# Four more expert groups with a split down projection, and the low part of the down weights made two steps later

## The edit

`SPLIT_DOWN` goes from 9 to 13, so that the down projections of groups 9 to 12 are split too: nine one-pass matmuls each in place of three fp32 ones, with a high copy of the down weights on ScalarE, and a low part of the down weights and one of the hidden columns on VectorE. VectorE makes the low down weights of group n-2 in step n, right behind the weighing, where it made those of group n at the end of step n.

```diff
-SPLIT_DOWN = 9
+SPLIT_DOWN = 13
@@ VectorE's loop over the groups
             for n in range(EG + 1):
                 if 1 <= n <= EG:
                     weigh(n - 1)
+                if EARLY <= n - 2 < SPLIT_DOWN:
+                    low_down(n - 2)
                 if EARLY <= n + 3 < EG:
                     low(n + 3, GATE)
                 if LAG_T <= n < SPLIT_DOWN + LAG_T:
                     ht_low(n - LAG_T)
                 if EARLY <= n + 3 < EG:
                     low(n + 3, UP)
-                if EARLY <= n < SPLIT_DOWN:
-                    low_down(n)
                 if EG // 2 <= n < EG // 2 + CLAMP_STEPS:
                     clamp_gate(1, n - EG // 2)
```

## What the kernel has to compute

```python
h = _layernorm(x) * (1 + cb) + sb
router_logits = h @ gate_w
routing_weights, selected = jax.lax.top_k(router_logits, 8)
routing_weights = softmax(routing_weights)
gate = ragged_dot(hidden_sorted, gate_proj_w, group_sizes)   # 256 -> 96, fp32
up   = ragged_dot(hidden_sorted, up_proj_w, group_sizes)     # 256 -> 96
down = ragged_dot(silu(gate) * up, down_proj_w, group_sizes) # 96 -> 256
x = x + gb * sum(down * routing_weights)
```

## The kernel as it stood

| | before |
|---|---|
| median of 3 runs (lowest to highest) | 161.68 us (161.62 to 161.77) |
| profiled execution: its time | 161.73 us |
| profiled execution: span of the slowest core | 160.2 us |
| TensorE busy | 153.1 us (96%) |
| VectorE busy | 96.4 us (60%) |
| ScalarE busy | 90.4 us (56%) |
| GpSimd busy | 62.8 us (39%) |
| chain that ended last | TensorE 91%, DMA 4%, VectorE 1% |
| VectorE busy from 105 to 140 us | 35.0 of 35 us |
| ScalarE busy from 130 to 140 us | 6.51 of 10 us |
| TensorE's granted clock from 85 us on | 1.00 |

### One profiled run, no edit

The page is one execution under the profiler, slowest core; times in us unless marked ns, Lnnn a source line. Parts: engine busy times, 40 slices in busy tenths (PEclk is TensorE's granted clock), DMA queues, the critical chain, the costliest instruction groups (busy, mean ns, idle before and its releaser), DMA issues.

```text
span 160.2 us, 3227 instructions; the slowest of 8 cores (155.7 to 160.2 us)
## 1 busy us (share of the span) xinstructions
PE 153.1 (96%) x949; PEld 140.9 (88%) x949; DVE 96.4 (60%) x218; ACT 90.4 (56%) x160; POOL 62.8 (39%) x48
## 2 busy tenths in 40 slices
PE   6499999999999999999999999999999999999991
PEld 6499989888898888988898897999999999999980
DVE  1235544793236812478249946499999999973302
ACT  3401756478656678566778112797888757622220
POOL 1111046559999679999999301000000000000000
PEclk9956999999999999999999999999999999999999
DMA  4899989999995000399995005999999200000000
GB/s 66 243 319 346 253 285 307 301 330 317 330 323 242 4 2 0 115 290 285 297 323 232 5 4 133 311 266 304 346 341 393 79 0 0 0 4 0 0 0 33
DMA packets 8048, 29.76 MB, mean 186 GB/s; under 512 B 992, under 2 KB 1504, under 8 KB 7520
## 3 DMA queue, kind: packets, MB, share of 16 engines
q1 hardware_dynamic: 7744, 29.30, 57.1%
q10 hardware_dynamic: 288, 0.26, 0.8%
HBM read 29.43 MB, written 0.13 MB: 185 GB/s over the span
## 4 chain that ended last, share of the span: by engine, by line
PE 91%; DMA 4%; DVE 1%; issue 1%; POOLq 0%; ACTq 0%; DVEq 0%
PE bank L1145 7%; PE bank L1154 7%; PE bank L1146 7%; PE bank L1187 6%; PE bank L922 5%; PE bank L892 5%; PE bank L890 5%; PE bank L938 5%; PE bank L891 5%; PE bank L988 5%; PE bank L989 5%; PE bank L995 5%; PE bank L969 4%; DMA wmod_scale_a<-wmod 4%; PE bank L1011 3%; PE bank L1167 3%
## 5 line engine op out<-in xcount | busy, mean ns | idle before, releaser
L658 DVE TENSOR_TENSOR gu_lo<-gu,we_hi 128x768 fp32r<-128x768 f32 x24 | 26.3, 1108 | 0.0
L517 ACT ACTIVATE we_hi<-gu 128x768 fp32r<-128x768 f32 x32 | 25.3, 846 | 0.0
L1145 PE MATMUL bank<-we_hi,h_hi 128*128 128x384 f32 x64 | 23.3, 364 | 0.0
L1146 PE MATMUL bank<-gu_lo,h_hi 128*128 128x384 f32 x64 | 21.5, 336 | 0.0
L849 DVE SCALAR_TENSOR_TENSOR hidden<-bank,kept,silu_g 128x96 f32<-128x96 f32 x64 | 15.8, 316 | 7.7 <-PE bank L1154 6.4
L383 POOL TENSOR_TENSOR probs<-probs,row_inv 128x512 f32<-128x512 f32 x16 | 16.4, 1041 | 4.8 <-DVE row_inv L684 4.8
L1154 PE MATMUL bank<-we_hi,h_lo 128*128 128x384 f32 x64 | 16.5, 338 | 0.0
L472 ACT ACTIVATE probs<-bank,neg_max 128x512 f32<-128x512 f32 x16 | 11.0, 688 | 7.4 <-DVE neg_max L679 7.4
L688 DVE TENSOR_TENSOR pt_lo<-bank,pt_hi 128x512 fp32r<-128x512 f32 x16 | 10.7, 687 | 7.3 <-ACT pt_hi L480 7.2
L405 POOL TENSOR_TENSOR gu_lo<-gu,we_hi 128x768 fp32r<-128x768 f32 x8 | 14.5, 1835 | 0.0
L890 PE MATMUL bank<-keys_hi,qk_hi 128*128 128x512 f32 x32 | 13.8, 431 | 0.0
(11 more groups left out here) (128 smaller groups left out, 338.2 us busy)
## 6 DMA issues: line engine op xcount, KB each, us to landing
gu<-experts SPq DMA_DIRECT2D x16, 768.0 KB, 12.9
down<-experts SPq DMA_DIRECT2D x16, 384.0 KB, 13.5
wqk<-wqk SPq DMA_DIRECT2D x8, 512.0 KB, 9.5
wvo<-wvo SPq DMA_DIRECT2D x4, 1024.0 KB, 7.0
wmod_b<-wmod SPq DMA_DIRECT2D x1, 768.0 KB, 10.3
wmod_shift_a<-wmod SPq DMA_DIRECT2D x1, 256.0 KB, 6.2
wmod_scale_a<-wmod ACTq DMA_DIRECT2D x1, 256.0 KB, 6.4
x_rest<-x SPq DMA_DIRECT2D x1, 256.0 KB, 6.7
```

The lines of the kernel that those rows point to most:

```text
L517: nc.scalar.activation(we_hi[n % EARLY][:, part, :], gu[n % PLACES][:, part, :], ACT.Copy).then_inc(we_hi_done[part], 1)
L658: nc.vector.tensor_tensor(gu_lo[n % PLACES][:, part, :], gu[n % PLACES][:, part, :], we_hi[n % EARLY][:, part, :].bitcast(F32), ALU.subtra ...
L1145: nc.tensor.matmul(bank_cols, h2_hi[:, c, :], we_hi[n % EARLY][:, part, cols], start=(c == 0), stop=False)
L1146: nc.tensor.matmul(bank_cols, h2_hi[:, c, :], gu_lo[n % PLACES][:, part, cols], start=False, stop=False)
```

## Forecast, written ahead of the run

TensorE was taken to bound the expert stage: 0.44 us saved by the projections of groups 11 and 12, less 0.1 us of later transposes, gave 0.3 to 0.4 us. So 161.68 - 0.35 = 161.3 us, range 160.85 to 161.8.

## Measured

The kernel now needs 0.77% more time.

| | before | after |
|---|---|---|
| median of 22 runs each (lowest to highest) | 161.63 us (159.48 to 181.23) | 162.49 us (161.01 to 163.96) |
| ratio after / before, 95% interval | | 1.0077 (1.0047 to 1.0107) |
| profiled execution: its time | 161.73 us | 163.06 us |
| profiled execution: longest span of the eight cores | 160.2 us | 160.4 us |
| time less longest span | 1.5 us | 2.7 us |

The kernel became slower, by 0.8% with an interval of 0.5% to 1.1%; 161.3 us was forecast, and the range ended at 161.8. The ratio goes by the fast executions of each kernel alone, so it isn't the quotient of the two medians, which are over all 22 (1.0053).

The account below looks back on a forecast made before the run.

Parts of the forecast that it names:

- Four split down projections: TensorE, expert stage: splitting groups 9 to 12 takes about 0.22 us each, some 0.9 us in all, off its path.
- ScalarE has room for four more copies: ScalarE, expert stage: it gets four more copies and waits for TensorE in those steps anyway; no cost was given.
- VectorE's extra work makes it late: VectorE, up to group 12's weighing: 2.64 us more low parts; the weighing begins about 144.9 us, before 142.00, ends 145.9.
- The wait of 0.25 us for group 4's hidden copy: VectorE, running ahead once two low parts leave steps 5 and 6: waits an estimated 0.25 us for that unready copy.
- The transposes of group 12: TensorE, expert stage: could begin at 145.4 us, wait some 0.5 to 0.6 us, begin about 0.1 us later than before.
- Only the projections of groups 11 and 12: TensorE, behind group 12's transposes: 0.22 us saved each, 0.44 - 0.1 = 0.3 to 0.4 us won.
- The strongest way to the other side: VectorE regains half of 1.74 us; group 12's weighing another 0.9 us later, 162.2 us; slower by over 0.2%: chance 0.13.
- What the change does to the stage, it does to the time of the kernel: Whole kernel: the expert stage's gain was taken straight off the time, 161.68 - 0.35 = 161.3 us.

## Afterwards

### Why the prediction was wrong

The measured outcome, 162.49 us against 161.63, ratio 1.0077 (1.0047 to 1.0107), has two causes: some 1.2 us are lost behind the last instruction of the kernel, and 0.2 us in the expert stage, from VectorE's reciprocal of the kept sum to its last scaling (55.50 us instead of 55.31).

**The main one lies behind the last instruction.** The change makes TensorE's instruction stream 32 instructions longer (12 matmuls and 12 weight loads by the profile's counts of 949 and 961, and 8 waits by the source). The time less the longest span, that is what an execution takes outside its slowest core's instructions, was 1.49 to 1.62 us in all 55 executions of kernels with the shorter stream for which spans are known (of the 22 executions before in the result, one). For the changed kernel it was 1.74 to 3.36 us, median 2.75, in the 22 executions of the result: some 1.2 us more. On two other chips its median was 1.88 and 2.45 us, 0.3 and 0.9 us more than for the kernel before beside it. With 32 waits added behind TensorE's last matmul in the kernel before, and nothing else, it was 1.62 to 3.00 us (6 executions) with the expert stage unchanged at 55.3 us; with 20 waits added to VectorE's stream in the same way it stayed at 1.53 to 1.60 us. So the length of TensorE's stream is shown to lengthen the end, by as much as in the changed kernel on the same chip (1.67 to 3.05 us); a longer stream of ScalarE, which the changed kernel has too, was not tried by itself. What goes with it is a further block of instructions on queue 8, fetched 0.9 to 2.4 us after the core's last instruction: on one to five cores of eight in each of the seven profiled executions with a longer TensorE stream, on no core in the four with the shorter one. That this fetch itself is the time lost is argued and not shown. For it: in the profiled execution after, the core with the longest span fetched 2.2 us behind its last instruction, and the time less that span was 2.66 us. Against a simple link: with the 32 waits the longest core fetched too, 1.0 us behind, and it was 1.62 us; in the other five only shorter cores fetched late, with 1.51 to 1.96 us. Open is why only some cores fetch late, why so much later in one kernel than in another, and what a late fetch costs.

The two parts add up to 0.19 + 1.2 = 1.4 us, the ratio says 1.24 us (0.0077 x 161.63) with an interval of 0.8 to 1.7. The change of the medians over all executions, 0.86 us, is smaller; why is not shown.

The prediction, point by point:

- *Four split down projections take 0.22 us each, some 0.9 us, off TensorE's path.* Right. With the extra low parts of the down weights cut to 8 of 768 columns the stage took 54.40 us instead of 55.31: 0.91 us.
- *ScalarE has room for four more copies.* Right: no row has TensorE or VectorE newly waiting for them, and the kernel with those short low parts shows the whole gain with all four copies in place.
- *VectorE's extra work makes it late: its weighing of group 12's hidden columns, which TensorE then transposes, begins at about 144.9 us instead of 142.00 and ends at 145.9.* Right in kind and nearly in size: 145.10 and 146.10, of which 0.05 is that core's later start of the stage. The wait of 0.25 us for group 4's hidden copy came too, with 0.29.
- *The transposes of group 12 then wait 0.5 to 0.6 us and begin 0.1 us later than before.* This is the step in the stage that failed. TensorE waited twice, 0.52 us ahead of the transposes of group 11 and 0.56 us ahead of those of group 12, 1.08 us in all, and the latter began 0.66 us later than before. The term that was all but left out is the hand-over: from the end of the weighing to TensorE's first weight load 0.33 and 0.42 us went by, and to the first transpose of group 12 0.45 us, where the prediction let it start 0.1 us after the weighing ended. That is 0.35 of the 0.56 us by which the transposes came later than forecast (146.55 against 145.99); 0.15 is the weighing's own lateness, 0.05 the core's. It also named no wait ahead of the transposes of group 11, whose weighing ended 0.16 us after they could have started. That miss changed nothing, as the weighing of group 12 sets where TensorE stands behind both.
- *Only the projections of groups 11 and 12 come behind it and give 0.44 us, so 0.3 to 0.4 us are won.* The 0.44 us came: TensorE is 0.66 us behind at those transposes, and the last scaling 0.24 us (157.31 against 157.07). But with 1.08 us of waits the sum has the other sign: 0.91 - 1.08 = -0.17 us, measured -0.19 over the stage.
- *The strongest way to the other side was a VectorE 0.9 us later still, 162.2 us.* It didn't happen in that size.
- *What the change does to the stage, it does to the time of the kernel (161.68 - 0.35 = 161.3 us).* This is the step that failed most: it took the time as the span plus a constant. That constant was 1.49 to 1.62 us before, but 1.74 to 3.36 us with a TensorE stream 32 instructions longer, a term of some 1.2 us that the prediction put at nothing.

Of the change's two parts, VectorE's new order alone left the stage at 55.31 us, and the four more split groups alone made it 56.8 us. So the order was worth 1.3 us beside the split, without quite making up for VectorE's four more subtractions and four more low parts of hidden columns.

### What to carry to other kernels

When an engine off the critical path gets more work, find the one instruction of the critical engine that reads its result with the least slack, and count the hand-over with it: here a VectorE result that came some 0.6 us after TensorE could have used it, and 0.4 us between it and TensorE's next weight load, outweighed 0.9 us of saved matmul time. Compare the longest span with the time in every profile, before and after: where the gap between them grows, the rows of the engines don't show the cause, and waits added behind an engine's last instruction test for the length of its stream (32 of them left the stage at 55.3 us). If such a loss depends on where a count falls between two blocks, an edit that takes some instructions out of that engine's stream may be worth more than its rows say; none was tried here.

### What the runs showed of the hardware

- A TensorE stream longer by 32 instructions cost from nothing to 1.8 us behind the last instruction (1.51 to 3.36 us in 67 executions of all kernels with such a stream, against 1.55), while eight blocks go by on queue 8 within the span in both kernels. The ninth came behind it on 19 of 56 profiled cores. The Trainium skill, "Runtime: NRT & Kernel Launch", section "Instruction fetch mechanics", says that a taken branch whose target lies outside the two-page window forces a fetch before execution goes on. That would fit a fetch at the end of a stream; no run here tests it.
- Queue 8 moves 0.13 MB in 8 packets, 16 KB each; queue 14 moves 0.07 MB in 8 or 9, 8 KB each. VectorE's stream goes by the latter, as 20 waits added to it brought the ninth. So the 16 KiB that the Trainium skill states for a block in the same section hold for TensorE here, and not for VectorE.
- With the low down parts of groups 9 to 12 made by GpSimd, a VectorE subtraction of two SBUF tiles that began during a GpSimd one did nothing until that was done: 0.95 us became 2.22 and 2.44 us. The weighing, which has an operand in PSUM, ran beside GpSimd in 0.98 to 0.99 us as ever.
- In the same kernel TensorE waited up to 2.6 us ahead of a transpose, on all cores. On the five cores with a stage of 60.8 to 61.0 us the granted clock then fell for a stretch: on core 1 TensorE was busy for 1.68 of the 4 us from 143 to 147 us, and from 147.1 to 150.4 us the clock was 0.50 (1.2 GHz), then 1.00 again. On the three with 59.4 us it stayed at 1.00 in the stage. The difference is 1.5 us.
